# GpSimd makes the key-value outer products of tiles 1 to 7, and four splits of expert weights move four steps later

## The chip, the cores and the metric

The kernel runs on one core of a Trainium2 chip. Its time is the device time of one launch in microseconds (us), the median of several runs. The engines of the core run side by side, each through its own list of instructions in order, and meet at semaphores: TensorE (PE, whose weight loads are shown as PEld), VectorE (DVE), ScalarE (ACT), GpSimd (POOL), and SyncE (SP), which issues transfers.

## What is computed

A batch of 2 sequences of 1024 tokens with 128 features goes through an adaptively normalised block: causal linear attention with a gate, a soft mixture of 4 experts, and a routed top-2 mixture of 8 experts with limited capacity. The part that the change touches is the linear attention:

```python
q_phi = jax.nn.elu(q) + 1.0
k_phi = jax.nn.elu(k) + 1.0
kv = k_phi[..., :, None] * v[..., None, :]      # outer product, per token and head (16 heads of 8)
kv_prefix = jnp.cumsum(kv, axis=1)
k_prefix = jnp.cumsum(k_phi, axis=1)
num = jnp.einsum('bthd,bthdm->bthm', q_phi, kv_prefix)
denom = jnp.sum(q_phi * k_prefix, axis=-1, keepdims=True)
attn = num / (denom + 1e-06)
...
hid = jax.nn.silu(jnp.einsum('btd,efd->btef', h, w1) + b1)                  # soft experts
...
h = jax.nn.gelu(jnp.einsum('ecd,edf->ecf', disp, w_gate), approximate=False)   # routed experts
```

## The kernel before

The 2048 tokens are 16 tiles of 128 tokens, and four tiles are a block. A tile's outer products are 128 partitions by 1024 elements (`kv`, two buffers that the tiles use in turn). The code of each engine is one loop over steps `s` (block `b` and place `f` in it are `divmod(s, 4)`): step `s` does the attention of tile `s`, the projections of the next block, the gate and the norm of the block before, and, from step 7 on, the soft experts of earlier blocks. Nothing is scheduled by a planner; the order on each engine is the order of its code.

For tile `t` the steps are these. DVE's `outer(t)` (line 881) multiplies keys and values into `kv`; it needs the features `phi` of the block, and a free buffer (`tail_ps`, tile t-2 done on PE). PE's `prefix(t)` first multiplies `kv` by a triangular matrix (a running sum in 4 matmuls of 512 columns, into two banks that DVE must have read for tile t-1, `cum_read`), then adds the small products of the tile (`tail_ps`). DVE's `attend(t)` multiplies that sum by the queries (line 890, out of PSUM), takes the small products (894, 896), reduces (902), and divides (909 to 918, result `att`). PE transposes `att` and ACT copies it out.

A block's features come ahead of it: DVE's `rotate` makes two products (lines 837 and 839), POOL's `rotate_sum` adds them (line 417), ACT takes `exp` and `relu` (556, 557), and DVE's `feature` joins them (line 863). Rotate of block 1 is in step 2, its feature in step 3, ahead of `attend(3)`.

After the last tile of a block comes, at the next step, PE's `out_and_gate`, ACT's gate (line 577), then PE's `q_transpose` of the next tile, which takes the bank that the gate leaves, and one step later PE's `pointwise` and the next `prefix`. `warm(n)` is n matmuls on constants whose result nobody reads.

The weights of the experts are split into a high part (ACT `high_part`, line 505) and a low part (POOL `split`, line 398, 128x512). Splits 0 to 3 are of the soft experts and are needed from step 7 on; splits 4 to 7 (into `wuh` and `wul`) and 8 to 11 are of the routed experts, which run last. Splits 0 to 7 are done one a step in steps 0 to 7, at the end of ACT's step and after POOL's other work of the step. POOL also has `inv_std` (lines 386 to 391: four short operations that turn variances into scales, for the layer norms) and `difference` (line 404).

Of the kernel before, what the change touches and what calls it, by code (L numbers as in the profile page):

```python
# [28 lines left out]
ALU = mybir.AluOpType  # L29
# [3 lines left out]
P = 128  # L33
# [3 lines left out]
BT = 4  # L37
# [11 lines left out]
E1 = 4  # L49
# [18 lines left out]
def block_kernel(nc, x, small, proj, wmod, w1, w2, b2, w_up, w_down, const, cmask, out):  # L68
    with ExitStack() as ctx:
# [3 lines left out]
        def sem(name):  # L73
            return ctx.enter_context(nc.semaphore(name))
# [99 lines left out]
        def rows(e):  # L174
# [17 lines left out]
                             "diff_ready"))  # L192
        qkv_ps, qkv_ready, rot_parts, rot_ready, exp_ready, phi_ready = (
            sem(n) for n in ("qkv_ps", "qkv_ready", "rot_parts", "rot_ready", "exp_ready", "phi_ready"))
        kv_ready, cum_ps, tail_ps, qT_ps, qT_ready, cum_read, tail_read, state_ready, att_ready, attT_ps, attT_ready = (
            sem(n) for n in ("kv_ready", "cum_ps", "tail_ps", "qT_ps", "qT_ready", "cum_read", "tail_read",
                             "state_ready", "att_ready", "attT_ps", "attT_ready"))
        og_ps, gate_ready, x2T_ready, x2_ps, x2_ready, xm_ready, h2T_ps, h2T_ready, h2_split = (
            sem(n) for n in ("og_ps", "gate_ready", "x2T_ready", "x2_ps", "x2_ready", "xm_ready", "h2T_ps",
# [18 lines left out]

        LAG = BT + 3
        STEPS = NBLK * E1 + LAG
        LAST = NBLK - 1
# [30 lines left out]
        def wait_phi(engine, t):  # L254

            if t == 0:
                engine.wait_ge(phi0_ready, 1)
            else:
                engine.wait_ge(phi_ready, t // BT + 1)

        def up_weights(k):

# [93 lines left out]
        def _(pool):  # L356
# [57 lines left out]
            def rotate_sum(blk):  # L414
                pool.wait_ge(rot_parts, blk)
                a = phi[:, blk % 2]
                g.tensor_tensor(a, a, rot_b[:], ALU.add).then_inc(rot_ready, 1)  # L417

            def scatter(k, t, done):
                g.indirect_dma_start(out=line,  # L420
                                     out_offset=bass.IndirectOffsetOnAxis(dest_i[:, t, k:k + 1], 0),
                                     in_=h3r[:, t, :], in_offset=None).then_inc(done, 16)
# [12 lines left out]
            for s in range(STEPS):  # L435
                b, f = divmod(s, BT)
                if f == 3 and b >= 2 and live(b + 1):
                    rotate_sum(b + 1)
                if f == 2 and live(b - 1):
                    inv_std(1, b - 1)  # L440
                if f == 2 and b < 2:
                    rotate_sum(b + 1)
                if f == 0 and live(b - 3):
                    residual3(b - 3)
                if f == 1 and live(b - 3):
                    inv_std3(b - 3)
                if f == 1 and b - 4 == 1:
                    scatters(1, (1,))
                if f == 2 and live(b + 2):
                    inv_std(0, b + 2)  # L450
                if f == 3 and live(b):
                    difference(b)
                if s < 2 * E1:
                    split(s)
                if f == 2 and b - 4 == 0:
                    scatters(0)
                if f == 2 and b - 4 == 1:
                    scatters(1, (0,))
# [18 lines left out]
        def _(act):  # L477
# [61 lines left out]
            def qkv_evac(t):  # L539
                blk, j = t // BT, t % BT  # L540
                act.wait_ge(qkv_ps, t + 1)
                if j == 0 and blk >= 1:
                    act.wait_ge(phi_ready, blk)
                if j == 0 and blk >= 2:
                    act.wait_ge(kv_ready, BT * (blk - 1))
                    act.wait_ge(tail_ps, BT * (blk - 1))
                a_.activation(qk[:, j, :], ps[:, qkv_bank(t), 0:2 * D], ACT.Copy)
                a_.activation(vx[:, blk % 2, j, 0:D].rearrange("p (m h) -> p m h", m=DH),
                              ps[:, qkv_bank(t), 2 * D:3 * D].rearrange("p (h m) -> p m h", m=DH), ACT.Copy) \
                    .then_inc(qkv_ready, 1)  # L550
# [98 lines left out]
            for s in range(STEPS):  # L649
                b, f = divmod(s, BT)  # L650
                e = s - LAG

                def silus(c0):
                    if 0 <= e < NBLK * E1:
                        for c in range(c0, c0 + 2):
                            silu(e * FC + c)

                def query(s):
                    if s < TILES:
                        qT_evac(s)  # L660

                def attended(s):
                    if 1 <= s <= TILES:
                        attT_evac(s - 1)

                if f == 0:
                    if live(b + 1):
                        hT_evac(b + 1)
                    silus(0)
                    query(s)  # L670
                    if live(b - 2):
                        gwT_evac(b - 2)
                    attended(s)
                    if live(b - 1):
                        gate_evac(b - 1)
                    silus(2)
                if f == 1:
                    silus(0)
                    query(s)
                    if b + 1 < LAST:  # L680
                        x1_evac(b + 1)
                    if live(b - 1):
                        x2_evac(b - 1)
                    if live(b + 1):
                        qkv_evac(BT * (b + 1))
                    silus(2)
                    if live(b + 1):
                        qkv_evac(BT * (b + 1) + 1)
                        qkv_evac(BT * (b + 1) + 2)
                    attended(s)  # L690
                if f == 2:
                    if live(b + 1):
                        qkv_evac(BT * (b + 1) + 3)
                    if b >= 2 and live(b - 1):
                        xhat2(b - 1)
                    silus(0)
                    if live(b - 3):
                        h3T_evac(b - 3)
                    query(s)
                    if b == 1:  # L700
                        xhat2(0)
                    if live(b - 1):
                        h2T_evac(b - 1)
                    silus(2)
                    attended(s)
                if f == 3:
                    query(s)
                    if b + 2 == LAST:
                        xhat(LAST)
                    silus(0)  # L710
                    if live(b - 3):
                        route_exps(b - 3)
                    if live(b + 1):
                        phi_exp(b + 1)
                    if live(b - 1):
                        mix_exps(b - 1)
                    silus(2)
                    attended(s)
                    if b + 2 < LAST:
                        xhat(b + 2)  # L720
                if s < 2 * E1:
                    high_part(s)
            route_exps(LAST - 1)
            for e in range(E1):
                high_part(2 * E1 + e)
# [15 lines left out]
        def _(dve):  # L741
# [80 lines left out]
            def rotate(blk):  # L822

                dve.wait_ge(qkv_ready, BT * blk + BT)
                dve.wait_ge(phi_ready, blk)
                if blk >= 2:
                    dve.wait_ge(tail_ps, BT * (blk - 1))
                    dve.wait_ge(kv_ready, BT * (blk - 1))
                rotated(blk, 0, BT).then_inc(rot_parts, 1)

            def rotated(blk, j0, j1):
# [33 lines left out]
            def outer(t):  # L865

                blk, j = t // BT, t % BT
                wait_phi(dve, t)
                if t == 0:
                    dve.wait_ge(v_ones, 1)  # L870
                    dve.wait_ge(qkv_ready, 1)
                else:
                    dve.wait_ge(qkv_ready, BT * blk + BT)
                if t >= 2:
                    dve.wait_ge(tail_ps, t - 1)
                k_ = phi[:, blk % 2, j, D:2 * D].rearrange("p (h d) -> p h d", h=HEADS)[:, None, :, :] \
                    .broadcast_to([P, DH, HEADS, DH])
                v_ = vx[:, blk % 2, j, 0:D].rearrange("p (m h) -> p m h", m=DH)[:, :, :, None] \
                    .broadcast_to([P, DH, HEADS, DH])
                o_ = kv[:, t % 2, :].rearrange("p (m h d) -> p m h d", m=DH, h=HEADS)  # L880
                v.tensor_tensor(o_, k_, v_, ALU.mult).then_inc(kv_ready, 1)  # L881

            def attend(t):
# [251 lines left out]
            for s in range(STEPS):  # L1135
# [11 lines left out]
                if f == 3:  # L1147
                    if live(b - 1):
                        mix_a(b - 1)
                    if b == 0:  # L1150
                        feature(b + 1)
                if s + 1 < TILES and (f != 3 or b == 0):
                    outer(s + 1)
                if f == 0 and b + 1 == LAST:
                    conv_taps(b + 1)
# [106 lines left out]
        def _(pe):  # L1262
# [62 lines left out]
            def prefix(t):  # L1325

                blk, j = t // BT, t % BT
                kv_ = kv[:, t % 2, :]
                pe.wait_ge(kv_ready, t + 1)
                claim(B_KV, cum_read, t + 1)  # L1330
                claim(B_KV + 1, cum_read, t + 1)
                mm(ps[:, B_KV, :], tri, kv_[:, 0:512])
# [151 lines left out]
            for s in range(STEPS):  # L1484
# [8 lines left out]
                def downs(ahead=0):  # L1493
                    k = e - 1 + ahead
                    if 0 <= k < LAST * E1:
                        bank = mix_bank(k)
                        claim(bank, down_added, k + 1)
                        down(bank, w2_sb[:, k % E1], hid[:, k % 2], down_ps, hid_ready, k * FC)
                    if LAST * E1 <= k < NBLK * E1:
# [190 lines left out]
```

## Time and profile before

| | before |
|---|---|
| median of 3 runs | 344.59 us (343.26 to 349.27) |
| profiled execution, its own time | 346.08 us |
| its span, first to last instruction | 344.3 us |
| PE busy | 284.6 us (83%) |
| DVE busy | 220.7 us (64%) |
| ACT busy | 146.8 us (43%) |
| POOL busy | 125.2 us (36%) |
| mean granted clock of TensorE | 0.948 |

An engine's row says how long it had an instruction at work, over the whole span. The shares are means over stages of different kind, so what one operation is worth is to be read in the stretch that it stands in. The granted clock is the share of full speed that TensorE was given.

### The profile page before, as it was taken

The page shows a single profiled execution, that of the slowest core. Times are in us where ns is not written, and L with a number is a line of the kernel's source. Part 1 is how long each engine was busy: PE and PEld are TensorE (multiplying, and loading weights), DVE is VectorE, ACT ScalarE, POOL GpSimd, SP SyncE. Part 2 cuts the span into 40 slices and gives each one's busy share as a digit, 9 for nine tenths or more (in the row PEclk, how much of TensorE's full clock was granted, in tenths as well). Part 3 has the DMA queues.
Part 4 walks back from the last instruction along what each step waited for, and adds up shares of the span by engine and source line. Part 5 has one row for each costly group of instructions (what it writes and reads, how often), then busy time and mean ns, then how long its engine had stood idle before and what let it go on. Part 6 is the DMA issues. An engine that isn't in the chain of part 4 may idle for free.

```text
span 344.3 us, 5173 instructions
## 1 busy us (share of the span) xinstructions
PE 284.6 (83%) x1738; PEld 223.5 (65%) x1738; DVE 220.7 (64%) x708; ACT 146.8 (43%) x281; POOL 125.2 (36%) x147
## 2 busy tenths in 40 slices
PE   1888778879599899989899889999828799999900
PEld 1454444456567688658678679889826598999900
DVE  2269999994658886599856474454882636455305
ACT  3543362447825347342644463746000455433200
POOL 4102391192200203411102156245768425555730
PEclk9999999998899999999999999999956899999985
DMA  7996003000120000000000001001011312311138
GB/s 233 406 382 249 3 1 122 2 0 0 26 99 0 0 2 1 3 1 0 2 2 0 1 18 47 2 17 50 31 41 55 107 59 69 98 43 40 53 128 269
DMA packets 11913, 22.88 MB, mean 66 GB/s; under 512 B 1904, under 2 KB 6128, under 8 KB 11248
## 3 DMA queue, kind: packets, MB, share of 16 engines
q1 hardware_dynamic: 9264, 17.26, 14.5%
q0 software_dynamic: 2048, 4.25, 3.7%
q10 hardware_dynamic: 576, 1.05, 0.8%
q8 instruction: 14, 0.23, 0.3%
q14 instruction: 11, 0.09, 0.1%
HBM read 13.02 MB, written 9.54 MB: 66 GB/s over the span
## 4 chain that ended last, share of the span: by engine, by line
PE 50%; DVE 18%; ACT 8%; issue 8%; POOL 7%; DMA 5%; SPq 1%; POOLq 0%; ACTq 0%; DVEq 0%
PE ps L1274 47%; POOL line L420 3%; DVE qp L890 2%; DVE nd L902 2%; DMA wide<-chosen 2%; DMA proj_sb<-in_proj 2%; POOL rstd L389 2%; ACT xm L487 1%; DVE kv L881 1%; DVE phi L863 1%; ACT hid L618 1%; DVE st L763 1%; POOL phi L417 1%; PE ps L1597 1%; DMA phi<-line 1%
## 5 line engine op out<-in xcount | busy, mean ns | idle before, releaser
L1274 PE MATMUL ps<-w_sb,hid 128*128 128x128 f32 x448 | 53.5, 278 | 0.6 <-DVE acc L981 0.6
L1274 PEld LDWEIGHTS ps<-w_sb,hid 128*128 128x128 f32 x448 | 52.4, 194 | 1.7 <-DVE acc L981 0.8
L618 ACT ACTIVATE hid<-ps,s_sb 128x512 f32<-128x512 f32 x56 | 37.5, 685 | 21.1 <-PE ps L1274 20.5
L1274 PE MATMUL ps<-h2h,w1h 128*128 128x512 f32 x80 | 36.2, 452 | 4.6 <-ACT hid L618 4.3
L420 POOL DMA_INDIRECT line<-h3r,dest_i x32 | 31.4, 982 | 15.9 <-issue 8.5
L1274 PE MATMUL ps<-kv,c_sb 128*128 128x512 f32 x64 | 32.1, 626 | 2.2 <-DVE qp L890 2.1
L1274 PE MATMUL ps<-h2h,w1l 128*128 128x512 f32 x80 | 32.0, 400 | 0.0
L1274 PE MATMUL ps<-h2l,w1h 128*128 128x512 f32 x80 | 31.8, 398 | 0.0
L1274 PEld LDWEIGHTS ps<-wd_sb,hid 128*128 128x128 f32 x256 | 29.7, 192 | 0.9 <-ACT hid L293 0.2
L1274 PE MATMUL ps<-wd_sb,hid 128*128 128x128 f32 x256 | 30.0, 275 | 0.0
L890 DVE TENSOR_TENSOR qp<-ps,phi 128x1024 f32<-128x1024 f32 x16 | 19.5, 1218 | 16.3 <-PE ps L1274 16.3
L293 ACT ACTIVATE hid<-ps 128x512 f32<-128x512 f32 x32 | 19.2, 599 | 11.5 <-PE ps L1274 8.6
L472 POOL DMA_INDIRECT chosen<-xh,back_i x16 | 15.4, 960 | 19.6 <-DVE xh L1247 16.0
L1274 PEld LDWEIGHTS ps<-h2h,w1h 128*128 128x128 f32 x80 | 15.2, 190 | 10.3 <-issue 8.2
L1274 PE MATMUL ps<-cm_sb 128*128 128x256 bf16 x141 | 20.6, 307 | 1.4 <-DMA line<-h3r,dest_i 1.4
L902 DVE TENSOR_REDUCE nd<-qp 128x144 f32<-128x1152 f32 x16 | 21.5, 1344 | 0.1
L881 DVE TENSOR_TENSOR kv<-phi,vx 128x1024 f32<-128x1024 f32 x16 | 20.3, 1267 | 0.3
L1274 PEld LDWEIGHTS ps<-kv,c_sb 128*128 128x128 f32 x64 | 11.6, 194 | 12.8 <-issue 12.1
L398 POOL TENSOR_TENSOR w1l<-wst,w1h 128x512 fp32r<-128x512 f32 x8 | 11.7, 1479 | 21.3 <-ACT w1h L505 21.3
L472 POOL DMA_INDIRECT chosen<-xm,back_i x16 | 15.3, 958 | 10.1 <-DVE xm L1247 6.5
L1274 PEld LDWEIGHTS ps<-cm_sb 128*128 128x128 bf16 x141 | 15.5, 111 | 5.0 <-DMA line<-h3r,dest_i 1.5
L411 POOL TENSOR_TENSOR acc<-acc,modb 128x512 f32<-128x512 f32 x3 | 4.9, 1626 | 36.1 <-DVE acc L981 36.1
(213 smaller groups left out, 565.0 us busy)
## 6 DMA issues: line engine op xcount, KB each, us to landing
line<-wuh SPq DMA_DIRECT2D x8, 262.0 KB, 13.5
phi<-line SPq DMA_DIRECT2D x8, 262.0 KB, 2.7
wd_sb<-in_w_down SPq DMA_DIRECT2D x1, 2048.0 KB, 12.3
chosen<-wuh SPq DMA_DIRECT2D x4, 512.0 KB, 11.9
wst<-in_w_up SPq DMA_DIRECT2D x2, 1024.0 KB, 5.1
x_sb<-in_x SPq DMA_DIRECT2D x4, 256.0 KB, 6.2
wst<-in_w SPq DMA_DIRECT2D x1, 1024.0 KB, 7.3
w_sb<-in_w SPq DMA_DIRECT2D x1, 1024.0 KB, 10.0
```

Source lines behind the costliest of these rows:

```text
L293: nc.scalar.activation(hid[:, e % 2, c, :], ps[:, 2 + c, :], ACT.Gelu).then_inc(ehid_ready, 1)
L389: ins = g.tensor_tensor(tiles(rstd[i], blk), tiles(ve[i], blk), mhalf[:], ALU.pow)
L398: g.tensor_tensor(lo, wst[:, k % E1, :], hi.bitcast(F32), ALU.subtract).then_inc(w_split, 1)
L411: pool.wait_ge(pool_step, step(g.tensor_tensor(acc[:], acc[:], ga, ALU.mult)))
L417: g.tensor_tensor(a, a, rot_b[:], ALU.add).then_inc(rot_ready, 1)
L420: g.indirect_dma_start(out=line, out_offset=bass.IndirectOffsetOnAxis(dest_i[:, t, k:k + 1], 0), in_=h3r[:, t, :], in_offset=None).then_in ...
L472: g.indirect_dma_start(out=chosen, out_offset=bass.IndirectOffsetOnAxis(back_i[:, e, j:j + 1], 0), in_=xstage(e)[:, j, :], in_offset=None) ...
L618: a_.activation(hidden(e, u % FC), ps[:, B_UP[u % 2], :], ACT.Silu, bias=s_sb[:, c:c + 1]).then_inc(hid_ready, 1)
L881: v.tensor_tensor(o_, k_, v_, ALU.mult).then_inc(kv_ready, 1)
L890: v.tensor_tensor(qp[:, 0:DH * D].rearrange("p (m c) -> p m c", m=DH), ps[:, B_KV:B_KV + 2, :].rearrange("p b (m c) -> p (b m) c", m=4), q ...
L902: a = step(v.tensor_reduce(nd[:, 0, :], qp[:].rearrange("p (c d) -> p c d", d=DH), AX.X, ALU.add))
L1274: return m.matmul(o, l, r, start=start, stop=stop)
```

## The change

The outer products of tiles 1 to 7 are made by POOL (`outer_pool`), with the same operands; tile 0 and tiles 8 to 15 stay on DVE. They count on a semaphore of their own, `kv_pool`, and whoever waited for `kv_ready` waits for one or both. Splits 4 to 7, both parts, move from steps 4 to 7 to steps 8 to 11. PE gets a wait for a weight transfer of the start. The core of the diff:

```diff
+        POOL_OUTER = range(1, TPB)
...
+        def wait_outer(engine, t):
+
+            if t in POOL_OUTER:
+                engine.wait_ge(kv_pool, t)
+            else:
+                engine.wait_ge(kv_ready, 1 if t == 0 else t - len(POOL_OUTER) + 1)
...
+            def outer_pool(t):
+
+                wait_phi(pool, t)
+                pool.wait_ge(qkv_ready, BT * (t // BT) + BT)
+                if t >= 2:
+                    pool.wait_ge(tail_ps, t - 1)
+                o_, k_, v_ = outer_operands(t)
+                g.tensor_tensor(o_, k_, v_, ALU.mult).then_inc(kv_pool, 1)
...
-                if s < 2 * E1:
+                if s == 0:
+                    outer_pool(1)
+                if s < E1:
                     split(s)
+                if 2 * E1 <= s < 3 * E1:
+                    split(s - E1)
+                for t in {0: (2,), 1: (3,), 3: (4, 5), 4: (6,), 5: (7,)}.get(s, ()):
+                    outer_pool(t)
...
-                if s < 2 * E1:
+                if s < E1:
                     high_part(s)
+                if 2 * E1 <= s < 3 * E1:
+                    high_part(s - E1)
...
-                if s + 1 < TILES and (f != 3 or b == 0):
+                if s + 1 < TILES and (f != 3 or b == 0) and s + 1 not in POOL_OUTER:
                     outer(s + 1)
...
-                pe.wait_ge(kv_ready, t + 1)
+                wait_outer(pe, t)
...
+                        if k == 0:
+                            pe.wait_ge(w2_in, 32)
```

POOL in steps 0 to 4, before. `w1l` rows are splits 0 to 3, `phi<-phi,rot_b` is `rotate_sum` of block 1, `diff` is `difference` of block 0, and the last row is splits 4 and 5:

```order
L398 TENSOR_TENSOR w1l<-wst,w1h 128x512 [waits w_high] x2
L417 TENSOR_TENSOR phi<-phi,rot_b 128x1024 [waits rot_parts]
L386 TENSOR_SCALAR ve<-mv 128x4 [waits var0_ready]
L387 TENSOR_SCALAR shift<-mv 128x4
L389 TENSOR_TENSOR rstd<-ve,mhalf 128x4 [waits pool_step]
L391 TENSOR_TENSOR shift<-shift,rstd 128x4 [waits pool_step]
L398 TENSOR_TENSOR w1l<-wst,w1h 128x512 [waits w_high]
L404 TENSOR_TENSOR diff<-wide 128x512 [waits x1_ready]
L398 TENSOR_TENSOR w1l<-wst,w1h 128x512 [waits w_high]
L398 TENSOR_TENSOR wul<-wst,wuh 128x512 [waits w_high] x2
```

POOL in the same steps, now (lines of the changed kernel; from the third split on):

```order
L419 TENSOR_TENSOR w1l<-wst,w1h 128x512 [waits w_high]
L447 TENSOR_TENSOR kv<-phi,vx 128x1024 [waits tail_ps,qkv_ready,phi_ready]
L438 TENSOR_TENSOR phi<-phi,rot_b 128x1024 [waits rot_parts]
L407 TENSOR_SCALAR ve<-mv 128x4 [waits var0_ready]
L408 TENSOR_SCALAR shift<-mv 128x4
L410 TENSOR_TENSOR rstd<-ve,mhalf 128x4 [waits pool_step]
L412 TENSOR_TENSOR shift<-shift,rstd 128x4 [waits pool_step]
L419 TENSOR_TENSOR w1l<-wst,w1h 128x512 [waits w_high]
L425 TENSOR_TENSOR diff<-wide 128x512 [waits x1_ready]
L419 TENSOR_TENSOR w1l<-wst,w1h 128x512 [waits w_high]
L447 TENSOR_TENSOR kv<-phi,vx 128x1024 [waits tail_ps,qkv_ready,phi_ready] x4
```

The outer product of tile 3 (the first `kv` row) now stands between split 1 and `rotate_sum` of block 1. Those of tiles 4 to 7 (the last row) stand behind split 3, where splits 4 and 5 were.

DVE in steps 2 and 3, before: `rotate` of block 1, the outer product of tile 3, `attend(2)`, `feature` of block 1, the outer product of tile 4, `attend(3)`:

```order
L837 TENSOR_TENSOR phi<-qk,c_sb 128x1024 [waits phi_ready,qkv_ready]
L839 TENSOR_TENSOR rot_b<-qk,c_sb 128x1024
L881 TENSOR_TENSOR kv<-phi,vx 128x1024 [waits tail_ps,qkv_ready,phi_ready]
L890 TENSOR_TENSOR qp<-ps,phi 128x1024 [waits att_ready,cum_ps]
...
L918 TENSOR_TENSOR att<-nd,rden 128x8x16 [waits attT_ps,dve_step]
L863 SCALAR_TENSOR_TENSOR phi<-rot_b,qk 128x1024 [waits exp_ready]
L881 TENSOR_TENSOR kv<-phi,vx 128x1024 [waits tail_ps,qkv_ready,phi_ready]
L890 TENSOR_TENSOR qp<-ps,phi 128x1024 [waits att_ready,cum_ps]
```

DVE in the same place, now:

```order
L875 TENSOR_TENSOR phi<-qk,c_sb 128x1024 [waits phi_ready,qkv_ready]
L877 TENSOR_TENSOR rot_b<-qk,c_sb 128x1024
L924 TENSOR_TENSOR qp<-ps,phi 128x1024 [waits att_ready,cum_ps]
...
L952 TENSOR_TENSOR att<-nd,rden 128x8x16 [waits attT_ps,dve_step]
L901 SCALAR_TENSOR_TENSOR phi<-rot_b,qk 128x1024 [waits exp_ready]
L924 TENSOR_TENSOR qp<-ps,phi 128x1024 [waits att_ready,cum_ps]
```

Both `kv` rows are gone, and each `attend` follows at once what stood ahead of its outer product.

POOL in steps 8 to 12, now (`wul` rows are splits 4 to 7; before, the same stretch had none of them, and the other rows in the same order):

```order
L419 TENSOR_TENSOR wul<-wst,wuh 128x512 [waits w_high] x2
L407 TENSOR_SCALAR ve<-mv 128x4 [waits var1_ready]
L408 TENSOR_SCALAR shift<-mv 128x4
L410 TENSOR_TENSOR rstd<-ve,mhalf 128x4 [waits pool_step]
L412 TENSOR_TENSOR shift<-shift,rstd 128x4 [waits pool_step]
L419 TENSOR_TENSOR wul<-wst,wuh 128x512 [waits w_high]
L438 TENSOR_TENSOR phi<-phi,rot_b 128x1024 [waits rot_parts]
L425 TENSOR_TENSOR diff<-wide 128x512 [waits og_ps,x1_ready]
L419 TENSOR_TENSOR wul<-wst,wuh 128x512 [waits w_high]
L432 TENSOR_TENSOR acc<-acc,modb 128x512 [waits down_added]
```

Split 6 now stands ahead of `rotate_sum` of block 3, and split 7 ahead of the first residual sum.

## Rows read from the trace of the kernel before

**Rows 1.** By stretch: length; PE, PEld, DVE, ACT, POOL busy (x); clock; DMA share.

```profile
20.66:48.70 28.04, 22.46 (x106) 13.47 (x107) 25.59 (x42) 12.34 (x31) 10.53 (x9) 1.00 0.39 147
48.70:61.70 13.00, 10.94 (x47) 6.02 (x48) 12.76 (x21) 3.32 (x8) 4.34 (x3) 1.00 0.24 81
61.70:77.50 15.80, 12.43 (x60) 7.82 (x59) 15.08 (x37) 8.15 (x23) 9.06 (x9) 0.97 0.00 1
77.50:92.00 14.50, 10.39 (x45) 7.20 (x44) 8.18 (x17) 12.17 (x18) 3.60 (x4) 0.85 0.00 0
92.00:139.00 47.00, 44.91 (x258) 35.12 (x257) 36.42 (x82) 23.32 (x47) 6.06 (x7) 0.98 0.07 23
```

**Rows 2.** The chain that ended last, in steps 0 to 5: start, us, what.

```profile
27.25 1.23 DVE kv L881
...
46.41 2.27 DVE phi L863
...
50.57 1.22 DVE qp L890
...
51.92 1.96 PE ps L1274 x4
...
55.61 2.00 PE ps L1274 x4
...
57.63 0.69 ACT wmod_sb L577
```

**Rows 3.** Timeline of POOL: start, us, instruction, idle time before it.

```profile
36.14 1.27 POOL L398 TENSOR_TENSOR w1l<-wst,w1h 128x512 fp32r<-128x512 f32 x1 [6.53 <-ACT w1h L505]
41.07 3.28 POOL L417 TENSOR_TENSOR phi<-phi,rot_b 128x1024 f32<-128x1024 f32 x1 [3.66 <-DVE rot_b L839]
...
46.32 1.27 POOL L398 TENSOR_TENSOR w1l<-wst,w1h 128x512 fp32r<-128x512 f32 x1
47.54 2.02 POOL L404 TENSOR_TENSOR diff<-wide 128x512 f32<-128x512 f32 x1
...
128.58 2.38 POOL L417 TENSOR_TENSOR phi<-phi,rot_b 128x1024 f32<-128x1024 f32 x1 [12.99 <-DVE rot_b L839]
```

**Rows 4.** Timeline of DVE, steps 1 to 4.

```profile
33.17 1.21 DVE L890 TENSOR_TENSOR qp<-ps,phi 128x1024 f32<-128x1024 f32 x1
...
36.78 0.87 DVE L918 TENSOR_TENSOR att<-nd,rden 128x128 f32<-128x128 f32 x1
...
38.66 1.19 DVE L837 TENSOR_TENSOR phi<-qk,c_sb 128x1024 f32<-128x1024 f32 x1
39.77 1.22 DVE L839 TENSOR_TENSOR rot_b<-qk,c_sb 128x1024 f32<-128x1024 f32 x1
...
48.70 1.94 DVE L881 TENSOR_TENSOR kv<-phi,vx 128x1024 f32<-128x1024 f32 x1
```

**Rows 5.** Timeline of PE: prefix of tiles 1, 3, 5 and 7, and one warm.

```profile
30.01 1.88 PE L1274 MATMUL ps<-kv,c_sb 128*128 128x512 f32 x4
...
43.40 1.96 PE L1274 MATMUL ps<-kv,c_sb 128*128 128x512 f32 x4 [0.67 <-DVE qp L890]
...
49.23 1.25 PE L1274 MATMUL ps<-cm_sb 128*128 128x256 bf16 x10
...
61.24 1.88 PE L1274 MATMUL ps<-kv,c_sb 128*128 128x512 f32 x4
...
76.28 3.46 PE L1274 MATMUL ps<-kv,c_sb 128*128 128x512 f32 x4
```

**Rows 6.** Timeline of ACT: the last values of block 1, and high part 3.

```profile
36.89 0.27 ACT L548 ACTIVATE vx<-ps 128x128 f32<-128x128 f32 x1
...
48.47 0.62 ACT L505 ACTIVATE w1h<-wst 128x512 fp32r<-128x512 f32 x1
```

**Rows 7.** Busy time by stretch, as in rows 1: two stretches of low clock.

```profile
78.00:80.00 2.00, 2.00 (x6) 0.97 (x5) 0.00 (x0) 1.98 (x5) 1.94 (x2) 0.51 0.00 0
...
90.00:92.00 2.00, 2.00 (x7) 1.47 (x6) 1.51 (x3) 1.97 (x5) 1.18 (x1) 0.55 0.00 0
```

More of the change, by code:

```diff
@@ L194, in block_kernel @@
             sem(n) for n in ("qkv_ps", "qkv_ready", "rot_parts", "rot_ready", "exp_ready", "phi_ready"))
-        kv_ready, cum_ps, tail_ps, qT_ps, qT_ready, cum_read, tail_read, state_ready, att_ready, attT_ps, attT_ready = (
-            sem(n) for n in ("kv_ready", "cum_ps", "tail_ps", "qT_ps", "qT_ready", "cum_read", "tail_read",
+        kv_pool, kv_ready, cum_ps, tail_ps, qT_ps, qT_ready, cum_read, tail_read, state_ready, att_ready, attT_ps, attT_ready = (
+            sem(n) for n in ("kv_pool", "kv_ready", "cum_ps", "tail_ps", "qT_ps", "qT_ready", "cum_read", "tail_read",
                              "state_ready", "att_ready", "attT_ps", "attT_ready"))
@@ L259, in wait_phi, with wait_outers, outer_operands @@
                 engine.wait_ge(phi_ready, t // BT + 1)
+        def wait_outer(engine, t):
[3 more added lines that the diff above has]
+                engine.wait_ge(kv_ready, 1 if t == 0 else t - len(POOL_OUTER) + 1)
+        def wait_outers(engine, blk):
+            engine.wait_ge(kv_pool, min(BT * (blk + 1) - 1, len(POOL_OUTER)))
+            engine.wait_ge(kv_ready, max(1, BT * (blk + 1) - len(POOL_OUTER)))
+        def outer_operands(t):
+            blk, j = divmod(t, BT)
+            k_ = phi[:, blk % 2, j, D:2 * D].rearrange("p (h d) -> p h d", h=HEADS)[:, None, :, :] \
+                .broadcast_to([P, DH, HEADS, DH])
+            v_ = vx[:, blk % 2, j, 0:D].rearrange("p (m h) -> p m h", m=DH)[:, :, :, None] \
+                .broadcast_to([P, DH, HEADS, DH])
+            return kv[:, t % 2, :].rearrange("p (m h d) -> p m h d", m=DH, h=HEADS), k_, v_
         def up_weights(k):
@@ L544, in qkv_evac @@
                 if j == 0 and blk >= 2:
-                    act.wait_ge(kv_ready, BT * (blk - 1))
+                    wait_outers(act, blk - 2)
                     act.wait_ge(tail_ps, BT * (blk - 1))
@@ L827, in rotate @@
                     dve.wait_ge(tail_ps, BT * (blk - 1))
-                    dve.wait_ge(kv_ready, BT * (blk - 1))
+                    wait_outers(dve, blk - 2)
                 rotated(blk, 0, BT).then_inc(rot_parts, 1)
@@ L875, in outer @@
                     dve.wait_ge(tail_ps, t - 1)
[L876 to L880, printed above, removed]
+                o_, k_, v_ = outer_operands(t)
                 v.tensor_tensor(o_, k_, v_, ALU.mult).then_inc(kv_ready, 1)
```

## Prediction

> **What bounds the kernel now.** I read the busy time by stretch first [rows 1]. From 20.66 to 77.5 us, the steps whose outer products are to move, DVE is busy 53.43 of 56.84 us (25.59, 12.76 and 15.08), PE 45.83, POOL 23.93. DVE is the engine with no room there, and POOL looks half empty. From 92 us on it is turned round: PE 44.91 of 47 us, DVE 36.42. In between, 77.5 to 92 us, no engine is full: ACT has 12.17 of 14.50 us.
>
> The chain of waits then shows which dependences carry the time [rows 2]. It goes through `feature` of block 1 on DVE (46.41, 2.27 us), the first product of `attend(3)` (50.57), and then PE's prefix of tile 4 at 51.92, the gate's matmuls at 55.61 and ACT's gate at 57.63. So around step 4 DVE hands the chain to PE and ACT, and they carry it on to the prefix of tile 5 at 61.24 [rows 5]. What comes late at 51.92 comes late at 61.24.
>
> The timelines of POOL and DVE show a third thing, that the two hold each other up [rows 3, 4]. `rotate_sum` took 2.38 us alone and 3.28 us at 41.07, when DVE was in the outer product of tile 3; `feature` took 2.27 us beside POOL's split of 1.27 us from 46.32; the outer product of tile 4 took 1.94 us and not about 1.2, beside `difference`, itself 2.02 us. While `attend` works out of PSUM (33.17, 1.21 us) DVE is not slowed. So a POOL operation on two tensors in SBUF and a DVE operation on two tensors in SBUF take turns, each to its end. The Trainium skill says the same (SBUF — State Buffer, Who interferes with whom): a DVE instruction with two SBUF inputs contends with a GpSimd instruction that reads SBUF, and the loser waits for the whole of it. By that rule, the trace agrees, an outer product on POOL is not free for DVE: it can shut out `rotate`, `feature` and `att`.
>
> **Price of an outer product on POOL.** It does not occur in this trace. The nearest row is `rotate_sum`, also two fp32 inputs of 128x1024: 2.38 us alone, 3.28 us with DVE in its way [rows 3]. I take 2.4 when alone. The lower bound is twice `difference` without its wait, about 2 x 1.04 = 2.1 (2.02 less some 0.98 until `feature` ended). For the upper bound the operand patterns are unlike (eight elements in a row, then a jump; a value repeated eight times), so I allow 3.3. From DVE 7 x 1.2 = 8.4 us go.
>
> The Trainium skill (GPSIMD Engine Reference, Performance versus the Vector engine) has 4497 ns for a two-input operation of 2048 elements against 2293 on VectorE, and advises against GpSimd for elementwise work. Half of it is about 2.25 us; an estimate by that page would put the sum below lower by 0.3 us.
>
> **Step by step, from the rows.** Times are those of the trace of before unless I say "now".
>
> Steps 0 and 1. The features of tile 1 are there when DVE began that tile's product, at 27.25 [rows 2]; POOL makes it from about 27.3 to 29.7 now. PE reaches that tile's prefix at 30.01, after other matmuls, so it does not wait [rows 5]. `attend(1)` starts now when the prefix is done, 30.01 + 1.88 = 31.9, and not at 33.17 [rows 4]: 1.3 us earlier on DVE. PE gains nothing: its next work hangs on projections and on ACT.
>
> Step 2. DVE reaches `rotate` of block 1 earlier, but the last values of the block are out of ACT at 36.89 + 0.27 = 37.16 [rows 6], and POOL's split 1 runs from 36.14 to 37.41. The first product runs from 37.4 to 38.5 now (before from 38.66). POOL's product of tile 3 has waited behind split 1, takes its turn from 38.5 to 40.9, and `rotate`'s second product gets the turn after it, to 42.0. Then `rotate_sum` starts at 42.0, without the wait of 0.9 of before, and ends at 44.4, as before (41.07 + 3.28 = 44.35). If DVE gets both its products in first, tile 3's product ends at 42.0 and `rotate_sum` is the same. Gain: 0. The 1.3 us are lost behind POOL's queue.
>
> Step 3. ACT, split 2, `feature` and `difference` fall as before: `feature` ends at 48.7, `difference` at 49.56. Now `attend(3)` starts at 48.7, not 50.57: 1.9 us earlier. But tile 4's product is on POOL behind split 3. High part 3 is there at 48.47 + 0.62 = 49.1 [rows 6], the split runs 49.55 to 50.85 (1.27, no DVE in its way), the product 50.85 to 53.25. PE's prefix of tile 4, at 51.92 in the chain, starts at 53.3 now: **1.4 us late**. Here the early DVE is of no use: the wait for DVE has become a wait for POOL.
>
> Steps 4 and 5. From there the chain is PE and ACT: att transpose, gate, query transpose, projection, prefix of tile 5 at 62.6 instead of 61.24. DVE's first product of `attend(4)` waits for the prefix to about 55.3 and that of `attend(5)` goes 1.4 us late. The move of splits 4 and 5 takes 0.6 us of ACT and 1.3 us of POOL each off these steps, off this chain, so it gives nothing back. Tiles 5 and 6 are ready on POOL by 55.9 and 58.7, tile 7 some 2.4 us after PE is through with tile 5 (62.6, 1.9 for the prefix, about 0.8 for the small products, so 67.7), two tiles ahead of its use. None is waited for.
>
> Steps 6 and 7. PE comes 1.4 us late to the prefixes and the first expert matmuls. DVE is late by the same. That stretch (POOL free, ACT full) has 0.6 us of a high part less on ACT at its end, with PE's matmuls then in a row, so I take 0.
>
> Steps 8 to 11. Four times 0.6 us on ACT and 1.3 us on POOL go into 47 us in which ACT is busy 23.32 and POOL 6.06 [rows 1]. `rotate_sum` of block 3 at 128.58 is 1.3 us later behind split 6, and the `exp` that reads it stands behind other ACT work. Cost: 0; without that cover 1.3 us. SyncE's second load of `w_up` starts some 45 us later and is needed only after the last tile. The added wait of PE is for a load of the start: 0. Queued behind it would be all of PE.
>
> **Sum.** 0 + 1.4 + 0 + 0 = +1.4 us. The profiled execution took 346.08 us, 1.49 above the median of 344.59. 346.08 + 1.4 = 347.5, and less the same 1.49 this is a median of **346.0 us**: no change that can be measured. With the bounds of the price: the product stands twice in POOL's queue ahead of the prefix of tile 4 (tiles 3 and 4), so at 2.1 us it is +0.8, at 3.3 us +3.2: 345.4 to 347.8.
>
> **Rivals.**
> 1. DVE's time comes out whole. DVE is the full engine of 57 us, 8.4 us go, and the median is 344.59 - 8.4 = 336.2. For it: rows 1. Against it: the chain is with POOL in step 2 and PE from 51.92. Chance 0.06.
> 2. Some of it comes out. TensorE's clock was at 0.51 from 78 to 80 us and 0.55 from 90 to 92 [rows 7]; a prefix there took 3.46 us, elsewhere 1.88 or 1.96 [rows 5]. Such a stretch lasts some 2 us and loses 1 to 1.5. If the new timing has one or both less, or POOL's split 3 lies behind tile 4's need by less than I think, it is 1.4 - 1.5 to -3: 343 to 344.5. Chance 0.2.
> 3. The clock falls earlier. PE has its last filler at 49.23 + 1.25 = 50.48 [rows 5], and then waits to 51.92, now to 53.3: an idle stretch of 2.8 us instead of 1.4. In 77.5 to 92 us, where the low stretches were, PE was busy 10.39 of 14.50 us [rows 1]. If it falls to half there, the prefix (1.96) costs 1.5 more and what follows up to the gate about 1: 346.0 + 2.5 = 348.5. Chance 0.15.
> 4. The splits land on something in steps 8 to 11, `rotate_sum` of block 3 or DVE's two-input operations: one or two times 1.3, 347.3 to 348.6. Chance 0.08.
> 5. Slower: the product's operand pattern is dear on POOL. Its price p enters twice before tile 4's prefix, so the loss is 1.4 + 2(p - 2.4), which passes 2% (6.9 us) at p = 5.2; at 5.5 it is 352.2. For it: nothing in the trace has this pattern on POOL. Against it: the same pattern costs DVE nothing extra (it has 1.2 for 1024 elements with and without it). Chance 0.06.
>
> My forecast with its own range, 345.0 to 348.0, has 0.45.
>
> **How the numbers follow.** Two per cent, about what a measurement of this kernel can tell from no change, is 337.7 and 351.5 us. Faster by over 2% is nearly all of rival 1, 0.05; slower is rival 5 and a rest of rivals 3 and 4 together, 0.06; the rest, 0.89, is within. The range leaves out rival 1 and rival 5 and the ends of the others: 342.5 to 350.0.
>
> **What would show it.** Right: PE's prefix of tile 4 waits for POOL's `kv` and starts near 53.3; the POOL product near 2.4 us alone, longer beside `rotate` or `att`; `rotate_sum` of block 1 ends near 44.4 as before; `attend(3)` starts near 48.7, `attend(5)` near 64.5; DVE's busy time is 8 us less and POOL's 17 us more, and from step 8 on the two traces differ by a constant. Wrong: if the prefix of tile 4 follows DVE as before, or a product takes above 3.3 us, or the clock's low stretches are elsewhere.

## The result, and the profile after

The changed kernel takes 350.56 us (median of 4 runs, 349.37 to 351.77), the kernel before 344.89 (4 runs, the three of the table above among them). The ratio is 1.0149, with a 95% interval of 1.0104 to 1.0194: slower by 1.5%, where I had forecast no measurable change, and outside my range of 342.5 to 350.0. Ratios and their intervals are estimated from all runs but one slow run of the kernel before (440.96 us, clock 0.65), so they can differ a little from the quotient of two medians, which is 1.016 here. The profiled execution took 351.77 us, its span is 349.9.

The first section of the page of the changed kernel, the line of TensorE's clock in its second, and the group of the moved products in its fifth:

```profile
PE 285.3 (82%) x1738; PEld 225.7 (64%) x1738; DVE 215.1 (61%) x701; ACT 147.0 (42%) x281; POOL 134.3 (38%) x154
...
PEclk9969999999699989999999999999985899999985
...
L447 POOL TENSOR_TENSOR kv<-phi,vx 128x1024 f32<-128x1024 f32 x7 | 13.8, 1978 | 23.5 <-DVE phi L895 15.4
```

DVE has 5.6 us less work and POOL 9.1 more, and PE has as much as before. So no engine's work explains a span that is 5.6 us longer; waits and the clock must. The same stretches as in [rows 1]:

```profile
48.70:61.70 13.00, 9.11 (x53) 5.81 (x51) 10.71 (x18) 4.34 (x11) 10.37 (x7) 1.00 0.25 81
...
92.00:139.00 47.00, 41.64 (x215) 31.91 (x214) 30.73 (x72) 20.30 (x43) 8.99 (x9) 0.93 0.00 1
```

From 48.7 to 61.7 POOL is now the full engine, with 10.37 us against 4.34, and DVE has room. But the surprise is in the second line: from 92 to 139 us PE is busy 41.64 us and not 44.91, at a clock of 0.93 and not 0.98. I had set this stretch to nothing.

The starts of PE's prefix of each tile show where the two executions part. The table is worked out from the PE timelines: the start in each kernel less the start in the kernel before (30.01 for tile 1, 51.92, 76.28, 96.47, 119.43, 130.76, 177.69). The runs named e1 to e11 are the experiments below.

| tile | 1 | 4 | 7 | 8 | 10 | 11 | 15 |
|---|---|---|---|---|---|---|---|
| changed | 2.74 | 3.26 | 2.61 | 1.61 | 1.63 | 6.45 | 6.43 |
| e1, splits only | -0.16 | -0.17 | -0.52 | -2.22 | -2.20 | 3.98 | 3.99 |
| e2, products only | 0.48 | 1.00 | 3.55 | 3.40 | 3.39 | 3.51 | 3.49 |
| e3, norm ahead of split 5 | 2.78 | 3.31 | 2.66 | 0.97 | 0.95 | 0.96 | 0.96 |
| e4, wait filled | 2.68 | 3.20 | 2.55 | 0.85 | 0.85 | 4.21 | 4.20 |
| e5, e2 with norm first | 0.59 | 1.13 | 2.53 | 1.36 | 1.35 | 1.35 | 1.37 |
| e6, products first | 1.96 | 0.67 | 0.01 | -0.74 | -0.72 | -0.73 | -0.73 |
| e7, splits only, norm first | 1.54 | 1.54 | 1.15 | -0.54 | -0.54 | -0.52 | -0.52 |
| e8, high part early | 0.81 | 1.33 | 2.51 | 0.84 | 0.82 | 0.83 | 0.82 |

The offset at tile 1 is there before the first moved product is waited for: in the changed kernel's execution the transfer of `proj_sb` took 7.04 us, 5.24 before, and PE's clock fell in the start-up (the 6 in the third slice). It differs in each execution, so differences along a row are what counts. From tile 1 to tile 8 the changed kernel gains 1.1 us. From tile 10 to 11 it loses 4.8, all at one place, step 10.

What happens there. POOL, ACT and PE of the changed kernel, parts of their timelines (`wul` is split 5, `ve` to `rstd` are `inv_std` of block 1, `xm` is ACT's normalised block 1; the last fence is a stretch in the form of [rows 1]):

```profile
119.27 1.29 POOL L419 TENSOR_TENSOR wul<-wst,wuh 128x512 fp32r<-128x512 f32 x1 [12.38 <-ACT wuh L541]
120.64 1.09 POOL L407 TENSOR_SCALAR ve<-mv 128x4 f32<-128x4 f32 x1
...
122.12 1.04 POOL L410 TENSOR_TENSOR rstd<-ve,mhalf 128x4 f32<-128x4 f32 x1
```

```profile
118.57 0.62 ACT L541 ACTIVATE wuh<-wst 128x512 fp32r<-128x512 f32 x1
...
123.53 1.65 ACT L523 ACTIVATE xm<-x,shift,rstd 128x128 f32<-128x128 f32 x4 [3.23 <-POOL shift L412]
...
126.22 0.26 ACT L599 ACTIVATE qT<-ps 128x128 f32<-128x128 f32 x1
```

```profile
122.78 0.41 PE L1308 MATMUL ps<-vx,phi 128*128 128x144 f32 x2
126.53 0.85 PE L1308 MATMUL ps<-state,qT 128*128 128x144 f32 x2 [3.35 <-ACT qT L599]
```

```profile
126.00:130.00 4.00, 3.46 (x13) 3.19 (x14) 2.08 (x5) 1.75 (x4) 0.00 (x0) 0.57 0.02 4
```

And the same work in the kernel before, on POOL, ACT and PE:

```profile
113.33 0.38 POOL L386 TENSOR_SCALAR ve<-mv 128x4 f32<-128x4 f32 x1 [20.66 <-DVE mv L766]
```

```profile
118.56 1.64 ACT L487 ACTIVATE xm<-x,shift,rstd 128x128 f32<-128x128 f32 x4
...
121.24 0.28 ACT L563 ACTIVATE qT<-ps 128x128 f32<-128x128 f32 x1
```

```profile
121.56 0.51 PE L1274 MATMUL ps<-state,qT 128*128 128x144 f32 x2
```

Before, POOL had nothing ahead of the norm, and began it at 113.33, when DVE's variances were there, five us before ACT began `xm`. Now split 5 stands ahead of it. POOL sits 12.38 us in front of that split, which waits for a high part that ACT makes only at the end of step 9 (118.57), and the norm waits behind it with all its inputs there. ACT stands 3.23 us before `xm`, the query copy of tile 10 is behind `xm` on ACT, and PE waits 3.35 us for it. Then the clock is low (0.57 from 126 to 130 us), and the rest of the 4.8 us is there.

### The profile page after: what moved, and what is told of

It reads as the page before. It is cut to its first block, busy times and chain, and to the rows that moved or that the text cites. A ratio compares the mean times of both kernels' runs of the same rounds, so it can differ in the third digit from the quotient of the medians.

```text
span 349.9 us, 5173 instructions
## 1 busy us (share of the span) xinstructions
PE 285.3 (82%) x1738; PEld 225.7 (64%) x1738; DVE 215.1 (61%) x701; ACT 147.0 (42%) x281; POOL 134.3 (38%) x154
## 4 chain that ended last, share of the span: by engine, by line
PE 51%; DVE 16%; POOL 9%; issue 8%; ACT 8%; DMA 6%; SPq 1%; POOLq 0%; ACTq 0%; DVEq 0%
PE ps L1308 48%; POOL line L450 3%; DMA proj_sb<-in_proj 2%; DVE nd L936 2%; DMA wide<-chosen 2%; DVE qp L924 2%; POOL rstd L410 2%; ACT hid L654 1%; PE ps L1633 1%; ACT xm L523 1%; DVE st L801 1%; DVE phi L875 1%; DMA phi<-line 1%; DVE acc L1015 1%; POOL w1l L419 1%
## 5 line engine op out<-in xcount | busy, mean ns | idle before, releaser
L1308 PE MATMUL ps<-kv,c_sb 128*128 128x512 f32 x64 | 30.5, 599 | 2.6 <-POOL kv L447 2.5
L419 POOL TENSOR_TENSOR wul<-wst,wuh 128x512 fp32r<-128x512 f32 x4 | 5.1, 1281 | 55.9 <-ACT wuh L541 55.9
L447 POOL TENSOR_TENSOR kv<-phi,vx 128x1024 f32<-128x1024 f32 x7 | 13.8, 1978 | 23.5 <-DVE phi L895 15.4
L1308 PE MATMUL ps<-proj_sb,wide 128*128 128x384 f32 x32 | 14.7, 588 | 6.1 <-ACT wide L572 4.0
```

The lines of the kernel that those rows point to most:

```text
L419: g.tensor_tensor(lo, wst[:, k % E1, :], hi.bitcast(F32), ALU.subtract).then_inc(w_split, 1)
L447: g.tensor_tensor(o_, k_, v_, ALU.mult).then_inc(kv_pool, 1)
L1308: return m.matmul(o, l, r, start=start, stop=stop)
```

## The experiments

All times are compared with the kernel before on the same chip; its median in these sets was 345.3 to 345.6 us.

**The splits alone (e1).** The kernel before with

```diff
-                if s < 2 * E1:
+                if s < E1:
                     split(s)
+                if 2 * E1 <= s < 3 * E1:
+                    split(s - E1)
```

and the same for `high_part`.

> The kernel before with one part of the change alone: splits 4 to 7 in steps 8 to 11, the outer products on DVE. Theory (the norm behind a split): split 5 waits on POOL for ACT's high part at the end of step 9 and holds up inv_std of block 1 behind it, PE then waits some 3.3 us for the query copy of tile 10 in step 10, and with a low clock after it some 1.4 more: +4.5 to +5 us, ratio 1.013 to 1.015, the same jump at tile 11 in the trace. Rival (the outer products on POOL are dear): this kernel is at 1.00. Rival (POOL's splits take turns with DVE's two-input operations in steps 8 to 11): +1 to +3 us spread over several tiles, no jump at one.

Measured: 348.99 us, ratio 1.0101 (1.0057 to 1.0145). The wait is the same one to a hundredth; PE in this run:

```profile
118.95 0.41 PE L1278 MATMUL ps<-vx,phi 128*128 128x144 f32 x2
122.71 0.85 PE L1278 MATMUL ps<-state,qT 128*128 128x144 f32 x2 [3.35 <-ACT qT L565]
```

So the jump belongs to the splits and not to the products. In this execution it is 6.2 us and not 4.8, with the same wait; the clock stayed low for longer after it (0.50 from 122 to 128 us). The ratio is below what I expected, and the table shows why: from tile 1 to tile 8 this kernel gains 2.1 us on the kernel before (part of it clock: its prefix of tile 7 took 1.94 us and not 3.46), and only then it loses the 6.2.

**The products alone (e2).** The changed kernel with `split` and `high_part` back at `if s < 2 * E1`.

> The other part alone: outer products of tiles 1 to 7 on POOL, splits 4 to 7 in steps 4 to 7 as before. Theory: this part cost nothing, in the trace of the change PE was 0.9 us ahead of before by tile 8 once the later start is taken off; here the splits of steps 4 to 7 are in POOL's queue again, so -1 to +1 us, ratio 0.997 to 1.003. Rival (the outer products on POOL are dear): +4 us or more, ratio 1.012.

Measured: 350.22 us, ratio 1.0158 (1.0114 to 1.0203). My theory had this part at nothing, and fails here. POOL, ACT and PE of this run, step 6:

```profile
68.53 1.26 POOL L419 TENSOR_TENSOR wul<-wst,wuh 128x512 fp32r<-128x512 f32 x1 [5.25 <-ACT wuh L539]
69.75 1.97 POOL L447 TENSOR_TENSOR kv<-phi,vx 128x1024 f32<-128x1024 f32 x1
71.80 1.09 POOL L407 TENSOR_SCALAR ve<-mv 128x4 f32<-128x4 f32 x1
72.97 1.05 POOL L408 TENSOR_SCALAR shift<-mv 128x4 f32<-128x4 f32 x1
74.10 1.04 POOL L410 TENSOR_TENSOR rstd<-ve,mhalf 128x4 f32<-128x4 f32 x1
```

```profile
75.46 1.65 ACT L521 ACTIVATE xm<-x,shift,rstd 128x128 f32<-128x128 f32 x4 [5.14 <-POOL shift L412]
```

```profile
77.16 0.66 PE L1325 MATMUL ps<-c_sb,xm 128*128 128x128 f32 x4 [2.89 <-ACT xm L521]
```

My rival gave the right size, +4 us or more, but not the reason, that a product is dear on POOL: it took 1.97 us. It is the same fault as in the whole change with another culprit. Tile 7's product stands behind split 5, whose high part is made at the end of step 5, and ahead of the norm of block 0. The norm is late, and two of its 4-element operations take 1.1 us and not 0.23, in turns with DVE's `rotate`. PE waits 2.89 us. The two parts of the change therefore do not add: in the whole change the splits are gone from here, and the product is done at 69.2, before the norm is due. The price of the products alone, 5.5 us, is more than the 3.0 us that the trace has between tiles 1 and 15; the profiled execution was the fastest of the six (348.09 against 350 to 352).

**The norm ahead of split 5 (e3).** The changed kernel, POOL's order only:

```diff
-                if 2 * E1 <= s < 3 * E1:
+                if s == 2 * E1 + 2:
+                    split(s - E1 - 1)
+                if 2 * E1 <= s < 3 * E1 and s != 2 * E1 + 1:
                     split(s - E1)
```

> The changed kernel with one instruction moved on POOL: split 5 stands behind inv_std of block 1 in step 10, ahead of split 6. Theory (the norm behind a split): the jump of 4.8 us at step 10 is gone, the whole is -1 us against before, ratio 0.995 to 1.000. Rival (the splits' turns with DVE): still +2 to +3 us, ratio 1.006 to 1.009, as the number of splits in the stretch is the same.

Measured: 345.69 us, ratio 1.0011 (0.9980 to 1.0041), just above what I expected. POOL makes the norm at once again, and PE does not wait:

```profile
114.29 0.38 POOL L407 TENSOR_SCALAR ve<-mv 128x4 f32<-128x4 f32 x1 [8.04 <-DVE mv L806]
...
118.61 1.29 POOL L419 TENSOR_TENSOR wul<-wst,wuh 128x512 fp32r<-128x512 f32 x1 [2.06 <-ACT wuh L543]
```

```profile
122.52 0.51 PE L1310 MATMUL ps<-state,qT 128*128 128x144 f32 x2
```

1.0149 - 1.0011 is 1.38%, 4.8 us: the whole jump, for one instruction's place. The four splits are all still in steps 8 to 11, so the rival, their turns with DVE, is out.

**The high part early (e8).** POOL's order as in the change; ACT makes high part 5 in step 8:

```diff
-                if 2 * E1 <= s < 3 * E1:
+                if 2 * E1 <= s < 3 * E1 and s != 2 * E1 + 1:
                     high_part(s - E1)
+                if s == 2 * E1:
+                    high_part(s - E1 + 1)
```

> The changed kernel, POOL's order untouched; only ACT's high part 5 is made in step 8, so that split 5 has nothing to wait for in step 9. Theory (the wait inside POOL's queue, not its 1.3 us of work): the norm behind it runs on time again, -4.5 us against the change, ratio to before 1.000 to 1.003, like the run that moves split 5 behind the norm. Rival (the work or its turns with DVE count): 1.3 to 2 us of the 4.8 stay, ratio 1.005 or more.

Measured: 345.58 us, ratio 1.0009 (0.9993 to 1.0026). POOL does splits 4 and 5 in one go, long before the variances of the norm are there:

```profile
104.84 2.52 POOL L419 TENSOR_TENSOR wul<-wst,wuh 128x512 fp32r<-128x512 f32 x2 [24.73 <-ACT wuh L541]
114.17 0.38 POOL L407 TENSOR_SCALAR ve<-mv 128x4 f32<-128x4 f32 x1 [6.82 <-DVE mv L806]
```

So neither the split's 1.3 us nor its place alone is the cause, but its wait: with nothing to wait for it may stand ahead of the norm.

**The wait filled (e4).** The changed kernel with `if t == 10: warm(28, B_DN)` where PE waits.

> The changed kernel with 28 filler matmuls on PE in the place where it waits 3.35 us for the query copy of tile 10. Theory: of the 4.8 us some 1.4 are the low clock after that idle stretch (granted 0.57 from 126 to 130 us); with the wait filled the clock stays at 1.00 and the time falls by 1 to 1.5 us against the change, ratio to before about 1.010. If the clock is not moved by this idle stretch, it is as the change, 1.015, or longer by what the fillers overrun the wait.

Measured: 349.64 us, ratio 1.0105 (1.0073 to 1.0137), against 1.0149. The fillers run to the end of the wait, and the clock stays:

```profile
125.76 0.51 PE L1308 MATMUL ps<-state,qT 128*128 128x144 f32 x2 [0.30 <-ACT qT L599]
```

```profile
126.00:130.00 4.00, 4.00 (x31) 3.73 (x31) 3.33 (x9) 2.57 (x4) 0.00 (x0) 1.00 0.00 0
```

The jump is 3.4 us in this trace (0.85 to 4.21) instead of 4.8, so 1.4 us of it were the clock. The medians agree in size, though their intervals overlap.

**Products alone, norm first (e5).** As e2, but `outer_pool(7)` directly behind `inv_std` of block 0.

> The outer products on POOL, the splits where they were, and one product moved: tile 7's stands behind inv_std of block 0 in step 6 instead of ahead of it. Theory (whatever stands on POOL ahead of a norm is paid in full): in the run with the outer products alone PE waited 2.9 us for ACT's normalised block 0 in step 6, as inv_std stood behind split 5 and tile 7's product; this wait goes, -2.5 to -3 us against that run, ratio to before 1.006 to 1.009. Rival (the products' turns with DVE are what costs): the product still takes its turn in step 6, against rotate, so the ratio stays at 1.013 to 1.016.

Measured: 347.29 us, ratio 1.0064 (1.0036 to 1.0093), 3.2 us less than e2 by the ratios. The theory stands for a norm that PE waits for: what was ahead of it on POOL was paid. The product still takes its turn in that step, and PE no longer waits for `xm`:

```profile
76.23 0.66 PE L1327 MATMUL ps<-c_sb,xm 128*128 128x128 f32 x4
```

What is left, 0.6% above the kernel before, the trace places only in part: from tile 1 to 15 it has 0.8 us.

**Products of tiles 3 and 4 ahead of the splits (e6).** As e3, with

```diff
+                for t in {1: (3,), 3: (4,)}.get(s, ()):
+                    outer_pool(t)
                 if s < E1:
                     split(s)
```

> The run with split 5 behind the norm, and in addition the products of tiles 3 and 4 ahead of splits 1 and 3 on POOL. Theory: PE's wait for tile 4's product (2.50 us in the trace of the change) was split 3 ahead of it on POOL; it shrinks by 1.3 us, PE's prefix of tile 4 comes 1.3 us sooner, and with that everything to step 8: -1 us against that run, ratio to before 0.996 to 0.999. If the wait for DVE or ACT takes its place, no change, 1.001.

Measured: 343.37 us, ratio 0.9936 (0.9914 to 0.9958): 2.6 us better than e3 by the ratios, and the first version that is faster than both kernels. PE and POOL at tile 4:

```profile
52.59 1.98 PE L1312 MATMUL ps<-kv,c_sb 128*128 128x512 f32 x4 [1.28 <-POOL kv L447]
```

```profile
50.57 1.97 POOL L447 TENSOR_TENSOR kv<-phi,vx 128x1024 f32<-128x1024 f32 x1
52.49 1.27 POOL L419 TENSOR_TENSOR w1l<-wst,w1h 128x512 fp32r<-128x512 f32 x1
```

From tile 1 to 4 it gains 1.3 us, where the change loses 0.5. Of these 1.8 us, 1.2 to 1.3 are split 3, as expected (the wait for POOL is 1.28 us, not 2.50); the other 0.6 came before, in step 2, where `rotate` is no longer held up and `rotate_sum` of block 1 ends 0.6 us sooner, counted from tile 1. I had expected 1 us in all. The two profiled executions, of e3 and e6, differ by 3.1 us: only 0.9 between tiles 1 and 15, as e6's clock was low for longer around 90 us, 0.8 in the start-up, and 1.4 after tile 15, where nothing was edited. That last part stays unexplained.

**The splits alone, norm first (e7).** e1 with the edit of e3.

> No outer product on POOL; splits 4 to 7 in steps 8 to 11, split 5 behind the norm. Theory: with the splits alone PE was 2.1 us ahead of before by tile 8, and then lost 6.2 at one place; without that place it is 2 us faster than before, 343 us, ratio 0.992 to 0.996, and faster than both kernels. If the outer products on POOL do bring time, it is above the run that has them (1.0011); if the 2.1 us are the clock of one execution, it is 0.998 to 1.001.

Measured: 344.33 us, ratio 0.9969 (0.9948 to 0.9991), just above what I expected. It beats both kernels; e6 is 0.3% below it, with intervals that overlap. That points to products on POOL that bring a little in e6's order, and to none in e3's: e3, the same with the products of tiles 3 and 4 behind the splits, is 0.4% above e7.

**Fillers at tile 4 (e9, e10, e11).** In e5 and e8 the clock fell to 0.57 from 55 to 58 us, after PE's wait of 2.5 us for tile 4, which was rival 3 of the prediction. In the traces of the change, e2, e3 and e4, with the same wait, it stayed at 1.00 there. e5's stretch:

```profile
55.00:58.00 3.00, 2.77 (x10) 1.90 (x9) 1.58 (x3) 0.19 (x1) 0.00 (x0) 0.57 0.11 44
```

The filler count there was raised from 10 to 30 in e3 (e9), to 20 in e6 (e10), and to 22 in the kernel before (e11):

```diff
-                                warm((8, 0, 0, 14, 10)[s], B_DN)
+                                warm((8, 0, 0, 14, 30)[s], B_DN)
```

> The run with split 5 behind the norm, with 20 more filler matmuls on PE ahead of the prefix of tile 4, where it waits 2.5 us for POOL's product. Theory: the two traces in which TensorE's clock fell to 0.57 from 55 to 58 us were kernels with this wait, and they lost 1.4 us there between tiles 4 and 5; with the wait filled it does not fall there in any execution, so the median falls by 0.5 to 1.5 us against the run without it (1.0011), ratio 0.997 to 1.000. If the fall comes from elsewhere, no change, 1.001, or above it.

> The run with the products of tiles 3 and 4 ahead of the splits, with 10 more fillers in the same place, where it waits 1.28 us. Theory: that wait is about as short as the 1.4 us of the kernel before, in whose trace the clock stayed at 1.00 there, so the fillers bring 0 to -0.5 us, ratio 0.992 to 0.994.

> Control: the kernel before with 12 more fillers ahead of the prefix of tile 4, where it waits 1.4 us for DVE. Theory: the fall there belongs to the longer wait that the change makes, so this one is as before, ratio 0.998 to 1.001. If fillers there help the kernel before as much as the changed one, the gain of the other two is not the change's.

Measured: 1.0017 (0.9990 to 1.0044), 0.9931 (0.9908 to 0.9955) and 1.0013 (0.9987 to 1.0039): each within the interval of its kernel without fillers. The theory that this fall costs the median 0.5 to 1.5 us is not borne out. Stretches of e9 and then of e3:

```profile
52.00:55.00 3.00, 2.66 (x13) 1.36 (x12) 1.30 (x4) 0.00 (x0) 3.00 (x2) 1.00 0.86 284
...
88.00:91.00 3.00, 2.47 (x6) 2.02 (x7) 2.80 (x6) 2.97 (x6) 0.00 (x0) 0.50 0.00 0
91.00:94.00 3.00, 3.00 (x16) 2.80 (x14) 1.09 (x2) 1.16 (x4) 0.00 (x0) 0.50 0.02 5
```

```profile
55.00:58.00 3.00, 2.77 (x12) 1.81 (x13) 1.17 (x2) 0.00 (x0) 2.15 (x2) 1.00 0.74 295
...
88.00:91.00 3.00, 0.41 (x2) 0.40 (x3) 2.57 (x4) 2.97 (x6) 0.00 (x0) 1.00 0.00 0
91.00:94.00 3.00, 3.00 (x12) 2.46 (x11) 2.79 (x5) 2.97 (x8) 0.00 (x0) 0.53 0.00 0
```

With the fillers the clock is at 1.00 at tile 4, but in e3's own execution it was so too, and PE lost the same 0.5 us from tile 1 to 4 in both. With the fillers the clock is low for longer around 91 us. One execution each, so this is a reading and not a proof. e10 against e9, the orders of e6 and e3 with the fillers and on one chip, is 3.0 us less; their traces place 1.8 of it between tiles 1 and 4, where the order differs, and 1.4 between tiles 7 and 8, where e10's clock is low for a shorter time.

## Why the prediction was wrong, point by point

- **Steps 8 to 11, cost 0: this failed.** I compared the busy time in 47 us with what was added, and looked at `rotate_sum` of block 3 behind split 6. I did not look at what stands behind split 5, though the order rows in the section on the change show it: `inv_std` of block 1. What counted was no duration but the time at which split 5 may start. It measured +4.8 us (3.35 of wait, 1.4 of clock), shown by e1, e3, e8 and e4. The rival for these steps (number 4) had the wrong place and price, 1.3 or 2.6. So the two traces did not differ by a constant from step 8 on, as I had written: it was 1.6 us at tiles 8 and 10, and 6.4 from tile 11 on.
- **Price of a product on POOL, 2.4 us: too dear.** It took 1.95 to 2.01 us in this trace. That is below my lower bound of 2.1, which was twice `difference`.
- **Step 3, tile 4's prefix 1.4 us late behind POOL's queue: right in mechanism, too large.** PE waited 2.50 us for POOL's `kv`, and the prefix was 0.5 us late (2.74 at tile 1, 3.26 at tile 4). Two products at 0.4 us less each explain most of the difference. e6 shows that split 3 was about 1.3 us of the queue. The changed kernel's rows, to be set against the prefix of tile 4 in [rows 2]:

```profile
55.18 1.98 PE L1308 MATMUL ps<-kv,c_sb 128*128 128x512 f32 x4 [2.50 <-POOL kv L447]
```

```profile
51.94 1.27 POOL L419 TENSOR_TENSOR w1l<-wst,w1h 128x512 fp32r<-128x512 f32 x1
53.17 3.93 POOL L447 TENSOR_TENSOR kv<-phi,vx 128x1024 f32<-128x1024 f32 x2
```

- **Step 2, gain 0: nearly right.** DVE came to `rotate` no earlier than before, but by other means: `att` of tile 0 stood 1.4 us behind POOL's product of tile 2, a turn that the prediction left out, and `att` of tile 1 and `rotate` behind split 1 and the product of tile 3.

```profile
33.20 1.95 POOL L447 TENSOR_TENSOR kv<-phi,vx 128x1024 f32<-128x1024 f32 x1
```

```profile
33.59 1.82 DVE L952 TENSOR_TENSOR att<-nd,rden 128x128 f32<-128x128 f32 x1
...
41.40 1.80 DVE L875 TENSOR_TENSOR phi<-qk,c_sb 128x1024 f32<-128x1024 f32 x1
```

- **Steps 6 and 7, set to 0: a gain that I left out.** From tile 4 to 8 the trace gains 1.65 us. The prefix of tile 7, 3.46 us at the low clock in [rows 5], took 1.94: the low stretch of 78 to 80 us in [rows 7] is gone, as rival 2 had allowed for, while the later one lasts longer here (from 88 to 96 us). e1 and e7, without products on POOL, gain 2.1 there. But e5, which keeps the splits in these steps, has no low stretch at 78 to 80 either and gains 1.2 from tile 7 to 8. So much of this is the clock; what the splits' going brings apart from it is not shown.

```profile
78.89 1.94 PE L1308 MATMUL ps<-kv,c_sb 128*128 128x512 f32 x4
```

- **DVE not slowed out of PSUM: right, but read from the wrong row.** The row that I gave for DVE not being slowed out of PSUM (33.17, 1.21 us) does not show it, as POOL was idle from 29.6 to 36.14. The row at 50.57 in [rows 2] does, with 1.22 us beside POOL's split 3, which the timeline of the kernel before has from 49.53 to 51.77.
- **DVE 8 us less, POOL 17 more: too much.** 5.6 and 9.1. The products cost 13.8 us, POOL waited less on `rotate_sum` (2.36 us instead of 3.28, twice) and the splits, and DVE paid in turns for part of what it was spared.
- **The sum.** Along the trace it is -1.1 to tile 8 and +4.8 after it, 3.7 us, instead of +1.4. The medians differ by 5.7. The rest, some 2 us, lies outside the stretch from tile 1 to 15: in these two executions 2.7 in the start-up, less 0.8 after tile 15. That differs in every execution; whether the change moves it on average stays open. A hint that it does: for the nine kernels with products on POOL the measured difference lies 0.3 to 2.5 us above the one of their traces from tile 1 to 15, for the three without them (e1, e7, e11) -0.7 to 1.0 us. e9 to e11 tried one place of it, without effect.

## What to carry to other kernels

When an instruction moves on an engine that works through its list in order, list what stands behind it and compare when that could start with when the moved one may start; its duration was the smaller part here. Filling an engine that looks half empty makes a queue: put there what the critical engine waits for ahead of what is needed late, as the same work in another order was worth 2.6 us here (e3 to e6) and 4.8 us (change to e3). And two edits that each cost 1 to 1.6% alone need not add up.

## What the runs showed of the hardware that I had not expected

A product of 1024 fp32 elements with a repeated operand took POOL 1.95 to 2.01 us, less than the sum of two plain tensors of the same size, 2.36 to 2.38. Beside a two-input operation of DVE even a 4-element operation of POOL waits: `ve` took 1.09 us and not 0.23 at 120.64, and ended just behind DVE's outer product:

```profile
120.32 1.32 DVE L915 TENSOR_TENSOR kv<-phi,vx 128x1024 f32<-128x1024 f32 x1
```

And keeping PE busy through a wait kept its clock up in e4, and won 1.4 us in the trace, but in e9, where the clock had been up in e3's trace too, it won nothing.
